# In layer 1's last chunk TensorE gathers 16 columns and GpSimd 15, where it was 14 and 17

## What was changed

The two extra columns of the last chunk stay with POOL in layer 0 only. In layer 1 PE's last group has four columns, as in every other chunk, DVE picks four, POOL's list has its usual 15 columns, and ACT's wait count and its first column follow.

```
-                if k == CHUNKS - 1:
-
-                    to = gat[1 - s] if L == 0 else attr[s][:, Q - EXTRA:Q, :]
-                    places[G - TB:G - TB] = [(Q - EXTRA + t, to[:, t, :]) for t in range(EXTRA)]
+                if L == 0 and k == CHUNKS - 1:
+
+                    places[G - TB:G - TB] = [(Q - EXTRA + t, gat[1 - s][:, t, :]) for t in range(EXTRA)]
...
-                    act.wait_ge(gathered[1][s], 16 * (brought(FOURS - 1, 3) + G + EXTRA - TB))
+                    act.wait_ge(gathered[1][s], 16 * (brought(FOURS - 1, 3) + G - TB))
...
-                    fill_part(msg_a, n * FT, (n + 1) * FT, (0, Q - EXTRA)[L], CUT)
+                    fill_part(msg_a, n * FT, (n + 1) * FT, (0, Q)[L], CUT)
...
-                pick(L, k, s, 3, r, CUT, Q - EXTRA)
+                pick(L, k, s, 3, r, CUT, (Q - EXTRA, Q)[L])
...
-                gather_chunk(L, CHUNKS - 1, 1, looks=(0, 2), end=Q - EXTRA)
+                gather_chunk(L, CHUNKS - 1, 1, looks=(0, 2), end=(Q - EXTRA, Q)[L])
```

## The computation

```
h = relu(layernorm(x))
x = x + (1 + eps) * h + segment_sum(relu(h[src] + edge_attr), dst)
h = relu(layernorm(x))
e = (h[dst] - h[src]) @ theta_w.T + theta_b + (h @ phi_w.T + phi_b)[src]
x = x + segment_max(e, dst)
```

## The kernel as it stood

| | us |
|---|---|
| median of three runs | 1091.74 |
| lowest and highest | 1091.05, 1091.99 |
| the profiled execution | 1091.57 |
| its span in the trace | 1089.8 |

### Its profile

One profiled execution on the slowest core, in us unless ns is written; L12 is line 12 of the kernel. 1 busy time (PEld: TensorE's weight loads), 2 busy tenths in 40 slices (PEclk: granted clock), 3 DMA queues, 4 the chain that ended last, 5 costly groups with the idle time before them and its releaser, 6 DMA issues. The chain is left out here.

```text
span 1089.8 us, 22791 instructions
## 1 busy us (share of the span) xinstructions
PE 997.2 (92%) x8600; PEld 986.5 (91%) x8600; DVE 934.3 (86%) x1442; ACT 833.7 (76%) x695; POOL 797.9 (73%) x858
## 2 busy tenths in 40 slices
PE   3989999999999999995779999999999999999940
PEld 3989999999999999994679999999999999999940
DVE  9989999999999999997758888888889888888752
ACT  6898889888888988887465887888787878788610
POOL 6777777777777777775747777777777777777755
PEclk9999999999999999998569999999999999999955
DMA  7344444444434344442122333333333332323222
GB/s 212 75 124 141 126 138 129 132 134 117 147 99 155 107 144 121 142 123 90 27 48 75 82 97 88 98 84 95 86 96 86 95 88 68 114 67 96 76 46 34
DMA packets 73346, 111.70 MB, mean 102 GB/s; under 512 B 29214, under 2 KB 62814, under 8 KB 73308
## 3 DMA queue, kind: packets, MB, share of 16 engines
q1 hardware_dynamic: 46620, 90.83, 23.9%
q0 software_dynamic: 26688, 20.40, 13.2%
HBM read 69.52 MB, written 41.65 MB: 102 GB/s over the span
## 5 line engine op out<-in xcount | busy, mean ns | idle before, releaser
L1252 PE MATMUL banks<-parts,onehot 128*128 128x240 f32 x8340 | 953.8, 276 | 25.3 <-ACT parts L561 19.7
L1252 PEld LDWEIGHTS banks<-parts,onehot 128*128 128x128 f32 x8340 | 948.0, 190 | 28.0 <-ACT parts L561 19.9
L496 POOL DMA_INDIRECT gat<-table_d,src_i x392 | 370.7, 946 | 125.8 <-issue 119.1
L496 POOL DMA_INDIRECT attr<-table_d,src_i x386 | 366.0, 948 | 127.7 <-issue 117.3
L912 DVE TENSOR_SCALAR onehot<-keyraw,level 128x2052 fp32r<-128x2052 f16 (+1 forms) x156 | 328.7, 2108 | 9.1 <-DVE attr L975 6.6
L962 DVE COPY_PREDICATED banks<-mine,banks 128x192 f32<-128x192 uint8 (+2 forms) x642 | 268.6, 418 | 75.1 <-PE banks L1252 52.2
L578 ACT ACTIVATE gap<-keyraw,below 128x1026 f16<-128x1026 f16 (+2 forms) x130 | 240.2, 1847 | 3.6 <-DVE same L1017 0.4
L583 ACT ACTIVATE onehot<-gap 128x1026 fp32r<-128x1026 f16 (+2 forms) x130 | 228.7, 1759 | 2.9
L618 ACT COPY rows<-state 128x1488 f32<-128x1488 f32 x50 | 149.1, 2982 | 70.3 <-DVE state L919 64.5
L628 ACT ACTIVATE msg<-attr 128x1488 f32<-128x1488 f32 (+1 forms) x38 | 94.4, 2485 | 53.3 <-DMA attr<-table_d,src_i 46.2
L919 DVE TENSOR_TENSOR_SCAN state<-banks,msg 128x512 f32<-128x512 f32 x114 | 131.2, 1206 | 1.3
(11 more groups left out here) (154 smaller groups left out, 263.4 us busy)
## 6 DMA issues: line engine op xcount, KB each, us to landing
scan_d<-rows SPq DMA_DIRECT2D x50, 744.0 KB, 3.4
keyraw<-key_d SPq DMA_DIRECT2D x46, 513.0 KB
attr<-in_edge_attr_dram SPq DMA_DIRECT2D x24, 744.0 KB, 4.5
gat<-table_d,src_i POOLq DMA_INDIRECT x392, 2.5
attr<-table_d,src_i POOLq DMA_INDIRECT x386, 2.5
keyraw<-key_d SPq DMA_DIRECT2D x6, 544.5 KB
scan_d<-rows SPq DMA_DIRECT2D x2, 600.0 KB, 2.9
val<-scan_d,end_i POOLq DMA_INDIRECT x50, 2.4
```

The source lines that it names most:

```text
L496: nc.gpsimd.indirect_dma_start(out=place, out_offset=None, in_=table_d[L].ap(), in_offset=bass.IndirectOffsetOnAxis(ap=src_i[:, of:of + 1] ...
L1252: last_one = nc.tensor.matmul(place, onehots(s, w)[:, h, q * P:(q + 1) * P], parts[:, n, h:A:H, :], start=(n_group == 0 and o % 2 == 0 and ...
```

## Forecast, written ahead of the run

GpSimd's gathers were taken to set the end; 2.50 us saved, less the 0.35 or more by which the PE path then comes later, gives 2.15 us. Forecast 1089.5 us, range 1088.7 to 1090.6.

## Measured

About level: a run takes 0.19% less time than it did.

| | kernel before | changed kernel |
|---|---|---|
| median, us | 1091.53 (18 runs) | 1089.46 (18 runs) |
| lowest and highest | 1090.57, 1092.51 | 1088.75, 1091.11 |
| ratio, 95% interval | | 0.9981 [0.9975, 0.9988] |
| profiled execution (span) | 1091.57 (1089.8) | 1089.62 (1087.8) |

The changed kernel is 2.07 us or 0.19% faster; 2.15 us were worked out.

The account below looks back on a forecast made before the run.

Parts of the forecast that it names:

- What bounds the kernel: End of layer 1: GpSimd's gathers set the end, through ACT's copy of the last six columns at 1045.40.
- the slack on the other path: Before ACT's last copy: ACT's own work, reached through PE, is done at 1041.61, 3.79 us earlier.
- What the change takes away: Layer 1's attr gathers: two fewer at 1.25 us each, so GpSimd's last gather starts 2.50 us earlier, at 1039.76.
- What it adds: PE's last group: 20 more matmuls, 2.23 us, and a wider DVE pick, 0.60; scans start 1.60 us later.
- PE's arrival: Layer 1's last groups: PE releases DVE at 1032.71 as before, and at 1037.17 after the last group.
- The sum: ACT's last copy waits for the later path, its unpacks, and starts at 1043.25 instead of 1045.40: gain 2.15 us.
- The closer stores: Layer 1's two scan stores: issued 2.20 us apart instead of 5.96, price 0 to 0.37 us, taken as 0.
- DVE beside the gathers: GpSimd's gathers beside 0.60 us more of DVE pick: cost 0, upper bound 0.60 us.
- The colliding stores: Rival at layer 1's end: second store waits behind the first, gain 1.78 us, 1089.79 or 1089.96; chance 0.20.
- the late gathers: Rival at ACT's last copy: gathers still end last, copy at 1043.50, gain 1.90, 1089.7 to 1089.8; chance 0.05.
- PE at half clock: Rival in PE's last group: 8.92 us, not 4.46, total 1093.9; chance 0.03 slower, 0.01 for a tie.
- the whole 2.50 us come through: Rival on the PE path: PE costs less than it seems, total 1089.1 to 1089.2; chance 0.07.

Follow-up runs that it names:

- PE's half alone: Kernel before, with PE taking 16 columns in layer 1's last chunk while GpSimd still issues its 17 gathers: 1090.98 us, ratio 0.9991.
- GpSimd's half alone: Kernel before, without GpSimd's two extra layer 1 gathers, PE still at 14 columns (two columns not computed): 1088.71 us, ratio 0.9973.
- the traces at 1.16 and 0.85 us: Changed kernel with third unpack on DVE (1089.02, again 1088.94 us); the same with three columns, not six, in layer 1's last part (1089.04 us).
- an edit without a gain in the old kernel: Third unpack moved from ACT to DVE: kernel before 1091.69 us, ratio 1.0001; changed kernel 1089.02 us, ratio 0.9976, again 1088.94 us, ratio 0.9972.

## Looking back

### Why the prediction was right, and where it was off

**What bounds the kernel.** The chain through POOL was the right thing to follow, and the slack on the other path was real: PE's half alone fitted into its 3.79 us.

**What the change takes away.** Two steps of 1.25 us: the last gather starts at 1039.57, where 1039.76 was worked out. In the changed kernel nothing waits for its landing, so that term can't be read there. Of its two ends, 2.37 us holds clear of the large store (2.42 to 2.43 in three experiments), and 3.14 us is the one trace beside it. The first three copies moved off the path; the scans have no wait before them.

**What it adds.** PE's 20 matmuls at 2.23 us: 4.48 us for the group of 40 against 4.46. The wider pick and the carry, 2.21 us from the pick to the scans: 2.20 (1037.71 to 1039.91). From the first scan to the end of the unpacks 3.83 us: 3.83 again (1039.91 to 1041.02 + 2.72), but the copy starts 3.72 us after the first scan, 0.15 us sooner than the 3.83 + 0.04 of the sum. The absolute times were off. DVE was released by the group before the last at 1033.23 and not at 1032.71, 0.52 us later. PE had entered layer 1 0.17 us later (559.31, not 559.14), and came 0.35 us later through it. ACT's last copy therefore started at 1043.63 and not at 1043.25. PE's arrival is the term of the sum that was mis-sized: 1.77 us of gain at that place, not 2.15. I had taken it from one execution as fixed. The gathers' side, taken from the same execution, was off by 0.19 us the other way.

Why PE came later stays open. It need not be chance alone. In the three traces with 17 gathers in this chunk DVE was released there at 1032.15 to 1032.71, in the one with 16 at 1032.44, and in the eight with 15 or fewer at 1033.07 to 1033.87. PE's added columns are not the reason, since with GpSimd's half alone, where PE has none, it is 1033.13. No run here tells chance from something else that goes with the edit.

**The sum.** POOL's end-row gathers started 1.78 us earlier (1050.12 to 1048.34), and the tail from there took 39.5 us in place of 39.7, so the span shrank by 2.0 us. On the medians it is 2.07 us. The tail's 0.2 us has nothing to do with the change: over all traces it takes 39.3 to 39.7 us. It made up for half of what PE's arrival cost, so the close agreement of the total with 2.15 is in part luck.

**The closer stores.** I took 0 of 0 to 0.37 us. It is 0: 2.52 us after the small store's issue, with 2.06 us between the two where 2.20 were worked out. The 4.06 us that I read from layer 0's end and held against the rival is what the table shows. At this distance the order of the two stores cost nothing, as there was a pause between their data. The page "DMA: Bandwidth & Descriptors" of the Trainium skill, section on queues, rings and completion order, says that each DMA engine takes the descriptors of a queue in ring order; the traces at 1.16 and 0.85 us, where 0.36 and 0.66 us were lost and the data had no pause, agree with it.

**DVE beside the gathers.** Cost at nothing, and that held: POOL's step stayed 1.25 us beside the wider pick (1037.07, 1038.32, 1039.57).

**The rivals.** The colliding stores, the late gathers and PE at half clock did not happen. That the whole 2.50 us come through did not happen either: GpSimd's half alone shows that 3.0 us were there, and that PE's path takes back the rest. The chances within the forecast, 0.33 for "faster by over 0.2%" and 0.31 for "same", were nearly even. The measured 0.19% lies on the edge, with the 0.2% inside its interval, so the runs don't tell the two apart.

### What to carry to other kernels

When work moves between two engines whose results meet in one place, cost both paths up to that place and take the later; the gain is what the relieved path gives, or the slack of the other less what the moved work adds to it, whichever is smaller (here 3.79 - 1.60 - 0.04 = 2.15, against 2.50 or more), and it stops where they cross. After such a move look again at what is last: here it was a chain of copies on ACT that had 3.8 us of slack before, and an edit without a gain in the old kernel is worth 0.6 us of that stretch in the new one. Take the arrival of an engine from more than one trace: it was the largest error of this sum. For effects of 0.2% compare distances inside the trace, such as from the first scan to what waits for the stores, since these repeated within 0.02 us where the medians of whole runs move by half a microsecond.

### What the runs showed of the hardware that I had not expected

An indirect gather's landing depends on which side of a 600 KB store it falls. Its consumer started 2.42 to 2.43 us after the gather's start when the store was issued 0.8 us or more behind that start, and 3.14 us when it had been issued 0.63 us ahead of it (one trace). In the kernel before with the third unpack on DVE, where the store was issued 1.02 us ahead of the last gather, it took 2.67 us (one trace).

Two stores issued 0.85 or 1.16 us apart behaved like a single one: their data moved without a pause, and from the first issue to the first operation that waited for both it was 4.03 to 4.06 us for 744 KB in all, whether split 600 and 144 or 672 and 72. No run changed the total. The wait ended 1.1 to 1.2 us after the last data had moved, at a distance of 2 us and more as well.
